# b2's correction for capped biases on VectorE, the convolution inside layer 2, and g1's memory statistics in layer 1

**Profile.** One profiled execution on the slowest core, in us unless ns is written; L12 is line 12 of the kernel. 1 busy time (PEld: TensorE's weight loads), 2 busy tenths in 40 slices (PEclk: granted clock), 3 DMA queues, 4 the chain that ended last, 5 costly groups with the idle time before them and its releaser, 6 DMA issues.

```text
span 143.0 us, 2086 instructions; the slowest of 8 cores (140.5 to 143.0 us)
## 1 busy us (share of the span) xinstructions
PE 124.9 (87%) x755; PEld 70.8 (49%) x755; DVE 106.8 (75%) x235; ACT 85.7 (60%) x151; POOL 48.3 (34%) x37
## 2 busy tenths in 40 slices
PE   1000699899999999999999999999999999999992
PEld 1000479544444543344444434444444468988881
DVE  0268989995598964989989508769999899306971
ACT  4002968089999798689246008689999796900000
POOL 5005997299999910000000003000000000099900
PEclk9999999999999999999999999999999999999999
DMA  3999999999999853000001950000000000000573
GB/s 89 263 291 294 322 319 388 307 313 334 352 336 339 318 192 131 0 0 0 0 0 25 163 110 2 0 0 5 0 0 0 0 0 5 0 0 33 184 250 125
DMA packets 9563, 19.62 MB, mean 137 GB/s; under 512 B 4785, under 2 KB 5809, under 8 KB 8658
## 3 DMA queue, kind: packets, MB, share of 16 engines
q1 hardware_dynamic: 9554, 19.50, 44.2%
HBM read 16.35 MB, written 2.10 MB: 129 GB/s over the span
## 4 chain that ended last, share of the span: by engine, by line
PE 79%; DVE 11%; DMA 7%; issue 0%; SPq 0%; ACT 0%
PE ph L947 39%; PE ph L960 10%; PE po L960 10%; PE ph L974 9%; DMA consts_chain<-chain_rest_rows 7%; PE po L974 6%; DVE bn L530 3%; PE ps L1053 2%; PE ps L974 2%; DVE xs L578 2%; DVE xt_parts L583 2%; DVE consts_chain L572 2%; PE ph L1070 1%; DVE wsum L609 1%; DVE mv L535 0%
## 5 line engine op out<-in xcount | busy, mean ns | idle before, releaser
L947 PE MATMUL ph<-xt_parts,w_q 128*128 128x512 f16 x256 | 55.9, 379 | 0.4 <-DVE w_q L624 0.4
L947 PEld LDWEIGHTS ph<-xt_parts,w_q 128*128 128x128 f16 x256 | 24.9, 98 | 30.4 <-DVE xt_parts L583 0.7
L359 POOL TENSOR_SCALAR w_q<-w_raw,inv_gamma 128x512 int16<-128x512 f32 x10 | 22.7, 2282 | 3.9 <-DVE inv_gamma L595 3.9
L915 PE MATMUL ps<-ident 128*128 128x256 f16 x49 | 8.2, 319 | 12.6 <-DVE consts_chain L572 12.5
L369 POOL TENSOR_TENSOR x_rest<-x_rest,b_all 128x512 f32<-128x512 f32 x4 | 4.9, 1270 | 37.1 <-ACT b_all L511 37.1
L635 DVE TENSOR_TENSOR h_parts<-h,h_parts 128x512 f16<-128x512 f32 x16 | 12.1, 763 | 6.5 <-ACT h L436 6.5
L960 PE MATMUL ph<-w_q,h_parts 128*128 128x512 f16 x64 | 16.4, 379 | 0.0
L960 PE MATMUL po<-w_q,h_parts 128*128 128x512 f16 x64 | 16.4, 379 | 0.0
L432 ACT ACTIVATE h_parts<-ph,b_s 128x512 f16<-128x512 f32 x16 | 11.7, 731 | 5.6 <-PE ph L947 5.6
L355 POOL TENSOR_SCALAR w_q<-w_raw 128x512 f16<-128x512 f32 x6 | 11.6, 1954 | 9.6 <-DMA w_raw<-w 9.6
L364 POOL TENSOR_TENSOR b_sum<-b_sum,conv_t 128x512 f32<-128x512 f32 x1 | 1.3, 1275 | 36.1 <-ACT conv_t L499 36.1
(11 more groups left out here) (116 smaller groups left out, 201.2 us busy)
## 6 DMA issues: line engine op xcount, KB each, us to landing
w_raw<-w SPq DMA_DIRECT2D x9, 512.0 KB, 13.4
w_raw<-conv_w SPq DMA_DIRECT2D x4, 1024.0 KB, 13.3
w_raw<-w SPq DMA_DIRECT2D x3, 1024.0 KB, 18.9
xs<-memory_rows SPq DMA_DIRECT2D x2, 512.0 KB, 20.3
x_rest<-x_rows SPq DMA_DIRECT2D x2, 512.0 KB, 22.6
out_rows<-consts_chain SPq DMA_DIRECT2D x4, 256.0 KB, 2.9
consts_chain<-chain_rest_rows SPq DMA_DIRECT2D x1, 768.0 KB, 9.8
out_rows<-x_rest SPq DMA_DIRECT2D x3, 256.0 KB, 2.7
```

The costliest lines, as they stand in the source:

```text
L359: nc.gpsimd.tensor_scalar(w1_whole[:, c, :], w1_raw[:, c, :], inv_gamma[:, 0, 1:2], 1.0, ALU.mult, ALU.min).then_inc(w1_signs_made, 1)
L915: nc.tensor.matmul(ps[1][:, 0:2 * P], warm[:, 0:P], warm[:, :], start=True, stop=True)
L947: last = nc.tensor.matmul(z_bank(g, c)[:, :], w1_q[:, c, k * P:(k + 1) * P], part[:, k, :], start=(k == 0 and part is xt_hi), stop=(k == C ...
```

**Starting point.**

| what | value |
|---|---|
| time, 3 runs | 144.7 us median, 144.18 us the fastest |
| profiled execution, its own time | 145.04 us |
| its span on the slowest core (core 2) | 143.0 us |
| PE matmul busy | 124.9 us, 87% |
| DVE busy | 106.8 us, 75% |
| ACT busy | 85.7 us, 60% |
| POOL busy | 48.3 us, 34% |
| granted TensorE clock | 1.0 on core 2 |
| chain that ended last | PE 79%, DVE 11%, DMA 7% |

**Computes.**

```python
def _layernorm(x):
    m = mean(x); v = var(x)
    return (x - m) / sqrt(v + 1e-5)

def _quantize(W):
    gamma = mean(abs(W))
    return clip(round(W / (gamma + 1e-5)), -1.0, 1.0)

# x: (4, 2048, 512), ctx: (4, 77, 512), W1: (2048, 512), W2: (512, 2048)
mem = _layernorm(x)                                   # (4, 2048, 512)
comp = conv(mem[:, 1024:1024+77], conv_w, stride=4) + conv_b      # 19 rows
new_short = concat([mem[:, 1024+77:], ctx])
new_conv = concat([mem[:, 19:1024], comp])
x = x + concat([new_conv, new_short])                 # x1
h = relu(_layernorm(x) @ _quantize(W1).T + b1)        # b1 is scaled up: some of it is over 1024
out = x + h @ _quantize(W2).T + b2
```

**Change tried.** The excess over the cap is no longer split in three bfloat16 parts and multiplied by strip matmuls. VectorE adds `w2_q[:, c, :] * b1_over[:, c]` to `b2_sum` for each of the 16 chunks, one instruction each: 12 of them behind the first combination of W2 and ahead of `finish_tile`, and one after each of the first four pairs of g1's layer 1. The convolution's matmuls stand behind chunk 2 of layer 2 of g0, not ahead of chunk 0. The statistics of g1's memory rows are taken in chunks 7 to 10 of layer 1 of g0, the scales from them at chunk 13, and the first two additions of memory in chunks 14 and 15. Three chunks of W2 are rounded inside layer 1, not two, and ScalarE moves x1's rows of g0 later.

```diff
@@ -63,9 +63,12 @@
 WARM_FIRST = 4
 W1_FIRST_CUTS = ((0, 1), (1, 2), (2, CD))
 CONV_TURN_AT = 11
-W2_ROUND_AFTER = (13, 15)
+W2_ROUND_AFTER = (12, 14, 15)
+CONV_AFTER = 2
+G1_STATS_AT = 7
+G1_SCALES_AT = 13
 B2_SPREAD_AT = 12
-OVER_PARTS = 3
+OVER_FIRST = 12
 TILE_ORDER = (2, 3, 0, 1)
 WQ_LEAD = 5
 DMA = 16
...
@@ -358,10 +352,6 @@
                     pool.wait_ge(inv_gamma_ready[0], 1)
                     nc.gpsimd.tensor_scalar(w1_whole[:, c, :], w1_raw[:, c, :], inv_gamma[:, 0, 1:2], 1.0, ALU.mult,
                                             ALU.min).then_inc(w1_signs_made, 1)
-
-            pool.wait_ge(over_copied, 1)
-            pool.wait_ge(b2_loaded, DMA)
-            nc.gpsimd.tensor_tensor(b2_sum[:, :], b2_sum[:, :], over_rows, ALU.add).then_inc(b2_summed, 1)
 
             def add_b2(g, t, made, count):
 
...
@@ -483,20 +473,17 @@
                     act.wait_ge(conv_turned, 1)
                     nc.scalar.activation(conv_t[:, :, :].rearrange("p k w -> p (k w)"), ps[0][:, :],
                                          ACT.Copy).then_inc(conv_t_ready, 1)
+                if c == G1_SCALES_AT - 1:
+                    root(0, T, 2 * T, 3 * T + 1)
                 if c in W2_ROUND_AFTER:
                     round_w2(W2_ROUND_AFTER.index(c))
             for c in range(len(W2_ROUND_AFTER), CF):
                 round_w2(c)
-                if c == 5:
-                    root(0, T, 2 * T, 3 * T + 1)
-                if c == 13:
-                    for t in range(T):
-                        move(0, t)
-                    root(1, T, 2 * T, 4 * T + 1)
+            root(1, T, 2 * T, 4 * T + 1)
             for t in range(T):
                 first_rows(t)
-            act.wait_ge(over_summed, 1)
-            nc.scalar.activation(over_rows, over_bank[:, :], ACT.Copy).then_inc(over_copied, 1)
+            for t in range(T):
+                move(0, t)
             for t in range(T):
                 move(1, t)
             for p in range(PAIRS):
...
@@ -642,17 +629,19 @@
                 nc.vector.tensor_tensor(h_lo[:, c, raw], h32_pair(p)[:, odd * G:(odd + 1) * G][:, raw], h_hi[:, c, raw],
                                         ALU.subtract).then_inc(h_ready, 1)
 
-            def split_over():
-
-                dve.wait_ge(over_zeroed, 1)
-                left = b1_over[:, :]
-                for part in range(OVER_PARTS):
-                    nc.vector.tensor_copy(over_parts[:, :, part], left).then_inc(over_split, 1)
-                    if part < OVER_PARTS - 1:
-                        dve.wait_ge(over_split, part + 1)
-                        after(link(nc.vector.tensor_tensor(over_left[:, part, :], left, over_parts[:, :, part],
-                                                           ALU.subtract)))
-                        left = over_left[:, part, :]
+            over_done = [0]
+
+            def add_over(count):
+
+                for c in range(over_done[0], min(CF, over_done[0] + count)):
+                    if c == 0:
+                        dve.wait_ge(b2_loaded, DMA)
+                        dve.wait_ge(w2_quant, CF)
+                    else:
+                        dve.wait_ge(over_added, c)
+                    nc.vector.scalar_tensor_tensor(b2_sum[:, :], w2_q[:, c, :], b1_over[:, c:c + 1], b2_sum[:, :],
+                                                   ALU.mult, ALU.add).then_inc(over_added, 1)
+                over_done[0] = min(CF, over_done[0] + count)
 
             def make_sums(p):
 
...
@@ -719,7 +708,6 @@
             add_memory(0, 0).then_inc(x1_made, 1)
             after(capped)
             nc.vector.tensor_scalar(b1_s[:, :], b1_s[:, :], SCALE, None, ALU.mult).then_inc(b1_capped, 1)
-            split_over()
             dve.wait_ge(chain_loaded[1], DMA)
             for t in range(1, T):
                 made = stats(0, t, memory(0, t))
...
@@ -764,6 +752,8 @@
                 w2_done[0] = min(CF, w2_done[0] + count)
 
             for c in range(CF):
+                if c >= CF - 2:
+                    more_w2(1)
                 hidden_first_rest(c)
                 if c + WQ_LEAD < CF:
                     quantise_w1(c + WQ_LEAD).then_inc(w1_quant, 1)
...
@@ -785,8 +775,24 @@
                         w2_parts_added, 1)
                 elif c == 10:
                     invert_w2()
-
-            more_w2(len(W2_ROUND_AFTER))
+                t = c - G1_STATS_AT
+                if 0 <= t < T:
+                    if t % TH == 0:
+                        dve.wait_ge(xs_loaded[t // TH], DMA)
+                    made = stats(0, T + t, xs[:, 1, t, :])
+                if 0 < t <= T:
+                    variance(0, T + t - 1, last)
+                last = made
+                if c == G1_SCALES_AT:
+                    rest_scales(5)
+                elif c > G1_SCALES_AT:
+                    t = c - G1_SCALES_AT - 1
+                    if t % TH == 0:
+                        for j in range(HALVES):
+                            dve.wait_ge(x_loaded[j], DMA)
+                    add_memory(1, t).then_inc(x1_made, 1)
+
+            more_w2(1)
 
             def sum_conv():
                 dve.wait_ge(conv_done, 1)
...
@@ -799,25 +805,14 @@
                                             ALU.add).then_inc(conv_summed, 1)
                     so_far = conv_sum[COMP_AT:P, :]
 
-            for j in range(HALVES):
-                dve.wait_ge(xs_loaded[j], DMA)
-                dve.wait_ge(x_loaded[j], DMA)
-            for t in range(T):
-                made = stats(0, T + t, xs[:, 1, t, :])
-                if t > 0:
-                    variance(0, T + t - 1, last)
-                last = made
-                more_w2(1)
-            variance(0, 2 * T - 1, last)
-            rest_scales(5)
-            for t in range(T - 1):
+            for t in range(CF - 1 - G1_SCALES_AT, T - 1):
                 add_memory(1, t).then_inc(x1_made, 1)
                 more_w2(1)
 
             added = link(add_memory(1, T - 1))
             for t in range(T):
                 if t == T - 1:
-                    more_w2(1)
+                    more_w2(4)
                     sum_conv()
                     after(added)
                     dve.wait_ge(conv_summed, RATE)
...
@@ -845,6 +840,7 @@
                 second_rows(t)
             more_w2(CF)
             combine_w2(0)
+            add_over(OVER_FIRST)
             for n, t in enumerate(TILE_ORDER):
                 finish_tile(t, n, y0_banks[t])
             combine_w2(1)
...
@@ -856,6 +852,7 @@
                 make_sums(p)
                 if p > 0:
                     comb_rest(p - 1)
+                add_over(1)
             comb_rest(PAIRS - 1)
             combine_w2(3)
 
...
@@ -928,8 +925,6 @@
                 if g == 1 and 2 <= c < MM1_BANKS:
 
                     pe.wait_ge(out_ready, c - 1)
-                if g == 1 and c == 1:
-                    pe.wait_ge(over_copied, 1)
                 if c == 0 and g == 1:
                     pe.wait_ge(rows_turned, T * DMA)
                 elif c == 0:
...
@@ -1060,28 +1055,16 @@
                 if c == CONV_TURN_AT:
                     w2_total()
                     turn_conv()
-            conv()
-            def sum_over():
-
-                pe.wait_ge(over_split, OVER_PARTS)
-                for c in range(CF):
-                    pe.wait_ge(w2_quant, c + 1)
-                    strip = c % RATE
-                    last = nc.tensor.matmul(over_bank[strip * STRIP:(strip + 1) * STRIP, :], over_parts[:, c, :],
-                                            w2_q[:, c, :], start=(c < RATE), stop=(c >= CF - RATE),
-                                            tile_position=(0, strip * STRIP))
-                last.then_inc(over_summed, 1)
-
             for c in range(CF):
                 layer2_first(c)
-                if c == CF - 2:
-                    sum_over()
+                if c == CONV_AFTER:
+                    conv()
             for c in range(CF):
                 layer1(1, c)
                 if c == B2_SPREAD_AT:
 
 
-                    pe.wait_ge(b2_summed, 1)
+                    pe.wait_ge(over_added, CF)
                     for q in range(QUARTERS):
                         last = nc.tensor.matmul(ps[1][q * QP:(q + 1) * QP, 0:DQ], ones[:, 0:QP],
                                                 b2_sum[:, q * DQ:(q + 1) * DQ], start=True, stop=True,
```

More of the change, by code:

```diff
@@ L148, in xattn_ffn_program @@
         sums = sb("sums", [P, SUM_RING, CS], F32)
-        over_parts = sb("over_parts", [P, CF, STRIP], BF16)
-        over_left = sb("over_left", [P, 2, CF], F32)
         b2_all = sb("b2_all", [P, D], F32)
@@ L199, in xattn_ffn_program @@
         m4_tiles = (ph[3], po[0])
-        over_rows = conv_t[:, :, :].rearrange("p k w -> p (k w)")
         m1_copy, u2, u3 = conv_rows, conv_sum, conv_bias
-        over_bank = ph[3]
         y0_banks = (po[0], po[1], ph[0], ph[1])
@@ L254, in xattn_ffn_program @@
         conv_summed = sem("conv_summed")
```

(2 more changed lines are left out.)

**After the run.** New time over old: 1.018, so slower.

The changed kernel took 148.35 us (median of 4 runs, 147.11 us the fastest), the kernel before 144.83 us (median of 4, 144.18 us the fastest). The ratio to the kernel before is 1.018 with a 95% interval from 1.0111 to 1.0249: slower, beyond what the measurement leaves uncertain, by an amount that lies around the bound of 2%. The range of 143.5 to 146.3 us did not hold it. The profiled execution took 147.33 us, with a span of 145.5 us on core 0.

A forecast was written before the change was run, and what follows sets the result against it. TensorE was taken to bound the kernel from layer 1 of g0 on. The terms -1.0 + 1.3 + 0.2 made 0.5 us slower, less what is absorbed elsewhere: 144.9 us, no change by the 2% bound, range 143.5 to 146.3 us.

The forecast's parts named there:

- TensorE bounds the kernel from layer 1 on: From layer 1 of g0 to the end, the chain of waits stays on TensorE almost without a gap.
- The price of the strip matmuls: Taking away the sixteen strip matmuls saves 0.98 us on TensorE's chain.
- the moved convolution costs the same where it goes: The convolution moves to another place in TensorE's order and costs the same there, so it adds nothing to the sum.
- weights that come late at the start of layer 2: At the start of layer 2, the convolution no longer hides the rounding of the weights: 0.2 us more.
- VectorE's last four additions reach TensorE: In g1's layer 1, four additions cost 2.8 us; waits take in 1.5 us, 1.3 us reach TensorE at layer 2.
- twelve additions fit beside layer 2: Twelve additions of about 0.75 us, 9 us in all, end just in time for the output of layer 2.
- The strongest way to the other side: In g0's layer 1, statistics, scales and two additions delay inputs; TensorE waits 3 us, kernel 147.9 us; slower by over 2%: 0.05.
- What is absorbed elsewhere: An amount taken off the 0.5 us slowdown, with no size or place given.
- The terms -1.0, +1.3 and +0.2: Strip matmuls gone, late additions reaching TensorE at g1's layer 2, and late weights at layer 2's start: 0.5 us slower.

**Why the prediction was wrong.**

The main cause: the convolution had stood between layer 1 and layer 2 of g0, and in its 3.57 us VectorE made W2's first quantised chunk ready. Moved behind chunk 2 of layer 2, it left TensorE with nothing to do for 1.97 us, and on each of the eight cores for 1.9 to 2.0 us. With only the convolution moved, the kernel before took 148.69 us, 3.0% more; with only the convolution put back, the changed kernel took 0.9984 of the time before.

- **That TensorE bounds the kernel from layer 1 on** was right, so that the change is worth what it takes from TensorE less the waits that it brings. The price of the strip matmuls was right too: 0.98 us on the chain. With the convolution back and the four late additions out, the span behind layer 1's start was 1.0 us under that of the kernel before.
- **That the moved convolution costs the same where it goes** was right for its own matmuls, 3.57 us at either place, and missed what it covered where it was. The prediction put 0.2 us for weights that come late at the start of layer 2. This is the step that failed: TensorE stood idle for 1.97 us there, and the move costs 2.1 us of TensorE's time. The kernel before showed it already. On its core 2 layer 1 ended at about 55.3 us, where the convolution begins (L1053), and the first clamp of W2 started at 57.26 us (L630), hidden behind the convolution (timeline of the kernel before, core 2, columns as above: start us, us, engine, line, operation):

```profile
55.24 3.64 PE L1053 MATMUL ps<-w_raw,conv_t 128*32 128x512 f32 x32
...
57.26 0.49 DVE L630 TENSOR_SCALAR w_q<-w_q 128x512 f16<-128x512 int16 x2
...
58.82 1.04 PE L960 MATMUL ph<-w_q,h_parts 128*128 128x512 f16 x4
```

With the convolution alone moved TensorE waited 2.3 us. The change does round W2's first chunk a chunk earlier, but puts the low part of chunk 13 and the scales of g1's memory ahead of its clamp in VectorE's order: on core 0 the chunk was rounded at 52.56 us and clamped from 55.45 us. With the clamp ahead of them, a wait of 0.2 us was left and the span behind layer 1's start was 1.5 us shorter.

- **The clock was not in the sum.** Behind the gap TensorE's granted clock fell to 0.50, 1.2 GHz, on some cores, for some 4 us, and cost 1.7 us there. As the metric is the slowest core, one such core is enough when it is not an early one. In the profiled execution it was core 0, the slowest, and in each of the changed kernel's four executions the slowest core had a mean clock under 0.99. How much of the measured time the clock makes up is not shown apart, as no run keeps the gap without the fall.
- **That VectorE's last four additions reach TensorE** was right. The prediction said 1.3 us where layer 2 of g1 begins, and TensorE waited 1.2 us; with the four left out the wait was gone and the span 1.2 us shorter.
- **That twelve additions fit beside layer 2** was nearly right: predicted as 9 us and just in time, they took 9.41 us, and VectorE took up the output of layer 2 right behind them, 0.7 us ahead of that layer's last matmul on core 1, where the kernel before had been there 1.3 us ahead. TensorE did not feel it. No run leaves the twelve out, but with the convolution back and only the four late additions left out, the kernel gained all of the strip matmuls' 1.0 us with the twelve in place.
- **The strongest way to the other side** had TensorE wait 3 us in layer 1 and the kernel at 147.9 us. The time came close to it, by another way: in layer 1 of g0 TensorE waited for nothing, and that layer took 28.4 us before and after.
- **What is absorbed elsewhere.** The terms -1.0, +1.3 and +0.2 make 0.5 us, so 145.2 us from the 144.7 us before; that the forecast was 144.9 us rests on 0.3 us absorbed elsewhere, for which it gave no row, and no trace shows it.

The sum by the traces, on core 2 at full clock: the stretch between the two layers 1, in which layer 2 of g0 and the convolution lie, was 32.2 us before, 31.1 us with the strip matmuls gone and the convolution in its old place, and 33.3 us in the changed kernel. That is -1.1 for the strip matmuls and +2.1 for the moved convolution. From g1's layer 1 on the late additions make +1.2 (55.5 and 56.7 us). Together it is +2.3 us within rounding, as measured (116.1 and 118.4 us); the fallen clock adds 1.7 us on the cores that it strikes. With 2.1 us in place of 0.2 us the prediction's own sum would have been 144.7 + 2.4 = 147.1 us, and the changed kernel's fastest executions took 147.11 and 147.33 us. In both the slowest core was one with a mean clock under 0.99, which is in no term of that sum, so this agreement is in part luck.

**What to carry to other kernels.**

Work that stands between two stages of the bounding engine may pay for itself by what it covers. Before it is moved, look when the next stage's first input is ready, on every engine that makes it, and compare that with the end of the stage ahead. When an input is late, look in the maker's order, not only at its busy time: VectorE had 1.59 us of idle time shortly ahead of the late clamp. And where an engine does a pair of chunks in 3.41 us and is asked for one each 3.46 us, as VectorE in g1's layer 1, added work of 0.67 us in each of four pairs is not made up again within eight.

**What the runs showed of the hardware that was not expected.**

A gap of about 2 us in an otherwise unbroken stream of matmuls was enough for the granted clock to fall from 1.0 to 0.50, but not on every core nor each time. In the profiled execution of the changed kernel it fell on one core of eight, in that with only the convolution moved on one, and in that without the four late additions on four, each time between 54 and 62 us, right behind the gap. In the profiled executions where the gap is gone (the convolution put back; that and the four late additions left out; W2's first chunk earlier in VectorE's order) no core's clock fell there, and the wait of 1.2 us at layer 2 of g1 was never followed by a fall. Over all executions, cores with a mean clock under 0.99 were 46 of 96 in the three kernels with the gap (15 of 32 changed, 15 of 32 with only the convolution moved, 16 of 32 without the four additions), and 17 of 192 in the three without it (9 of 80, four of them in one execution of 167.03 us, 2 of 32 and 6 of 80, in the order above). In the kernel before they were none of 104 on the chip of the two edited kernels with the gap, and 6 of 104 on that of the kernel with W2's chunk earlier. So it is the gap that matters and not where the convolution stands: with W2's chunk earlier it stands inside layer 2 too.

The clock of single cores also fell in the warm-up ahead of layer 1: with W2's chunk earlier, core 0 was at 0.50 from 21 to 24 us and started layer 1 at 27.86 us, the latest of the eight. A late start has other causes too: with the convolution back, core 1 kept its clock and started at 28.94 us. What picks the cores is open; no run here tells it.

The Trainium skill, Perfetto Trace Analysis, section Matmul Optimizations, advises to issue matmuls back to back, as the engine scales its power with its use; the traces here agree, with the 1.7 us that one gap of 1.97 us cost core 0 on top of itself.
